# Order of two loads on ScalarE's queue: the first query weights ahead of x of group 0, in a two-layer cross attention on 8 cores

## The chip, the cores and the metric

One Trainium2 chip, 8 cores. Each core runs the same program on its own 8 of the 64 sequences; the cores do not talk to each other. The time is the device time of the slowest core in microseconds (us).

## What is computed

Layer 0 is two cross attentions of x (64 sequences of 128 rows by 256) over two side inputs of width 128, with layer norms ahead, added to x, and then a layer norm and a dense layer with a residual. Layer 1 is one more cross attention over the first side input.

```
q = ln(x1) @ Wq + bq;  k = ln(x2) @ Wk + bk;  v = ln(x2) @ Wv + bv      # a: ctx_512, v: fside
ctx = softmax(q k^T * scale) @ v;  out = ctx @ Wo + bo
output = out_a + out_v + x
x = ln(output) @ fc_W + fc_b + output
x = x + softmax((x Wq + bq)(y Wk + bk)^T * scale) (y Wv + bv) @ Wo + bo  # y: ctx_512
```

## The kernel before

A core's 8 sequences form 4 groups (g = 0 to 3) of two sequences (b). The side inputs of a group are YV[g], index a = 0 for ctx_512 and a = 1 for fside. Weights are folded on the chip first: C[a] centres and scales the keys' side, keys(a) makes KT[a] from Wk[a] and C[a], multiply_A(a) multiplies KT[a] with WqT[a] into AT[a], turn_A(a) transposes it and scale_A(a) gives A[a]. With A, the scores of group g are x normed, transposed (turn_x) and multiplied (queries), and then multiplied with the normed and transposed side inputs (turn_yv, scores).

Every engine's order of work is written out by hand, and semaphores are the only link between engines. There is no planner.

- TensorE: dummy products, keys(0), turn_b1, dummy products, multiply_A(0), keys(1), turn_x(0), turn_A(0), multiply_A(1), turn_x(1), turn_A(1), multiply_M, the queries of groups 0 and 1, turn_yv(0), and so on to turn_yv(2), queries(3, 0), queries(3, 1), turn_yv(3), scores(2) and the rest.
- VectorE: make_C(0), measure_x(0), scale_x(0), measure_x(1), scale_x(1), norm_x(0), norm_x(1), measure_yv(0), scale_yv(0), scale_A(1), ... Each measure_x(g) waits for x_loaded[g] (two BATCH_NORM_STATS2, L1059). norm_x (L1091) waits for a root that GpSimd takes. Later come bias_W (L1010), which waits for bo_row, invert_sums(0), and norm_fside(3) (L1100), which turn_yv(3) needs.
- ScalarE: three loads (L582 to L584: X[0], WqT[0], WqT[1]), warm_exp, make_C(1), copy_keys(0), copy_A(0), copy_keys(1), copy_xT(0), copy_A(1), copy_xT(1), scale_A(0), ...
- GpSimd: constants, roots of the variances, sum_bo (L302), which waits for the load of `row`, and then shift_yv(3).
- SP issues all other loads: first (Wk[0] with all column vectors, L246), X[1] (L247), second (Wk[1], L248), YV[0] (L249), key_w1, X[2], YV[1], value_w[0], X[3], YV[2], YV[3], value_w[1], value_w1, fcW, row (L260), turned, Y1T.

Products have one line for all (L665, in `product`), so they are told apart by their tiles: `C,first` is keys(0), `C,second` keys(1), `WqT,KT` multiply_A, `xT,A` queries. L764 is turn_x and turn_o, L778 turn_yv, L672 the dummy products.

Of the kernel before, what the change touches and what calls it, by code (L numbers as in the profile page):

```python
# [66 lines left out]
def build(nc, x, yv, y1T, rows, wk, wqT, values_w, layer1_keys_w, layer1_values_w, fc_w, turned_w, out):  # L67
    with ExitStack() as stack:
        def sb(name, shape, dt=F32):
            return stack.enter_context(nc.sbuf_tensor(name, shape, dt))  # L70

        def sem(name):
            return stack.enter_context(nc.semaphore(name))
# [9 lines left out]
        WqT = [sb(f"WqT{a}", [128, CE, DQ + 1]) for a in range(2)]  # L83
# [70 lines left out]
        WqT_loaded = [sem(f"WqT_loaded{a}") for a in range(2)]  # L154
# [262 lines left out]
        def _(act):  # L417
            def copy(dst, src, s, scale=1.0):
                act.activation(dst, src, ACT.Copy, scale=scale).then_inc(s, 1)  # L419
# [158 lines left out]
            def copy_ctx1(g):  # L578
                act.wait_ge(ctx1T_ready, g + 1)
                copy(c1T[g][:], bank[C1T_BANK[g]][:, 0:256], c1T_copied[g])  # L580

            act.dma_start(X[0][:].rearrange("p b d -> p (b d)"), x[0]).then_inc(x_loaded[0], 16)  # L582
            act.dma_start(WqT[0][:].rearrange("p e d -> p (e d)"), wqT[0]).then_inc(WqT_loaded[0], 16)
            act.dma_start(WqT[1][:].rearrange("p e d -> p (e d)"), wqT[1]).then_inc(WqT_loaded[1], 16)  # L584
            warm_exp()
            make_C(1)
# [811 lines left out]
```

## Time and profile before

| | us |
| --- | --- |
| median of 3 runs | 72.12 (71.76 to 72.16) |
| the profiled execution | 72.39 |
| its longest span, core 0 | 70.6 |
| its shortest span, core 1 | 68.9 |
| busy on core 0: TensorE products | 63.6 (90%) |
| busy on core 0: VectorE | 49.5 (70%) |
| busy on core 0: ScalarE | 40.3 (57%) |
| busy on core 0: GpSimd | 31.0 (44%) |
| moved by the DMA engines on core 0 | 7.57 MB |

The span is the time from the first to the last instruction of one core. The execution's own time has 1.79 us more than the longest span. Busy TensorE is the time with a product under way; a pause of 1 us at the start weighs as much as one at the end, though the share shows only their sum. The loads fill the DMA engines in the first 27 us, and later only the stores run.

### The profile page before, as it was taken

What the parts mean: (1) busy time and instruction counts of PE and PEld (TensorE: products, weight loads), DVE (VectorE), ACT (ScalarE), POOL (GpSimd) and SP (SyncE); (2) the same over time, 40 slices, a digit from 0 to 9 for tenths busy, and PEclk for the clock granted to TensorE, in tenths of its full rate; (3) what the DMA queues carried; (4) which work ended last, traced back from release to release, by engine and by line L of the source; (5) the groups of instructions that cost most, each with busy time, mean ns of one, the idle gap of its engine ahead of it and who ended that gap; (6) DMA issues with size and microseconds to landing.
All of it is one profiled execution on the core that took longest, in us unless ns stands there. A gap on an engine that the chain in (4) does not pass through costs nothing.

```text
span 70.6 us, 1405 instructions; the slowest of 8 cores (68.9 to 70.6 us)
## 1 busy us (share of the span) xinstructions
PE 63.6 (90%) x434; PEld 57.6 (82%) x434; DVE 49.5 (70%) x184; ACT 40.3 (57%) x128; POOL 31.0 (44%) x51
## 2 busy tenths in 40 slices
PE   4999698999989990999999999999999999999920
PEld 4979566989679961999799999999989897978900
DVE  0080957599998819354728999989989995887450
ACT  0733055884897939997999866025130486386200
POOL 5143211647297058957995180359987000000000
PEclk9999999999999999999999999999999999999999
DMA  0988989989999730000000000000000000002635
GB/s 3 261 115 214 288 283 319 319 286 320 247 300 299 245 149 21 0 0 0 0 9 0 0 0 0 0 0 5 0 0 0 0 14 0 0 0 75 222 124 173
DMA packets 3991, 7.57 MB, mean 107 GB/s; under 512 B 400, under 2 KB 1680, under 8 KB 3984
## 3 DMA queue, kind: packets, MB, share of 16 engines
q1 hardware_dynamic: 3552, 6.70, 31.4%
q10 hardware_dynamic: 432, 0.79, 4.6%
q8 instruction: 3, 0.05, 0.3%
q14 instruction: 4, 0.03, 0.2%
HBM read 6.44 MB, written 1.05 MB: 106 GB/s over the span
## 4 chain that ended last, share of the span: by engine, by line
PE 54%; DMA 21%; SPq 13%; DVE 5%; issue 2%; POOL 1%; DVEq 0%
DMA row<-in_all 21%; PE bank L665 10%; PE bank L658 5%; PE bank L808 5%; PE bank L660 5%; PE bank L659 5%; PE bank L865 3%; PE bank L848 3%; PE bank L859 3%; PE bank L836 3%; PE bank L764 3%; PE bank L795 3%; PE bank L801 2%; DVE X L1206 2%; SPq L252 2%; DVE yvn L1100 2%
## 5 line engine op out<-in xcount | busy, mean ns | idle before, releaser
L665 PE MATMUL bank<-xT,A 128*128 128x256 f32 x32 | 7.7, 383 | 0.3 <-ACT xT L419 0.3
L665 PEld LDWEIGHTS bank<-xT,A 128*128 128x128 f32 x32 | 5.8, 190 | 1.2 <-issue 0.6
L310 POOL TENSOR_TENSOR rstd<-wide_var,nhalf 128x4 f32<-128x4 f32 x4 | 4.2, 1055 | 4.7 <-DVE wide_var L1085 4.5
L542 ACT ACTIVATE prob<-bank,nmax 128x128 f32<-128x128 f32 x16 | 5.7, 383 | 0.0
L672 PE MATMUL bank<-zeros 128*128 128x128 f32 x22 | 4.6, 383 | 1.0 <-POOL zeros L282 1.0
L377 POOL TENSOR_TENSOR X<-O,bias_row 128x512 f32<-128x512 f32 x4 | 5.0, 1281 | 0.8 <-ACT bias_row L419 0.8
L419 ACT ACTIVATE xT<-bank 128x512 f32<-128x512 f32 x6 | 3.6, 593 | 2.7 <-PE bank L836 2.7
L672 PEld LDWEIGHTS bank<-zeros 128*128 128x128 f32 x22 | 4.3, 294 | 1.0 <-POOL zeros L282 1.0
L306 POOL TENSOR_TENSOR rstd<-wide_var,nhalf 128x2 f32<-128x2 f32 x4 | 2.9, 727 | 4.6 <-DVE wide_var L1069 4.6
L325 POOL TENSOR_TENSOR prob<-prob,ri 128x512 f32<-128x512 f32 x4 | 4.2, 1054 | 1.6 <-DVE ri L1141 1.6
L1206 DVE SCALAR_TENSOR_TENSOR X<-bank,ri,X 128x256 f32<-128x256 f32 x8 | 3.7, 483 | 1.7 <-PE bank L865 1.6
L658 PE MATMUL bank<-Whi,chi 128*128 128x256 f32 x16 | 4.8, 298 | 0.0
L658 PE MATMUL bank<-Fhi,hi 128*128 128x258 f32 x16 | 4.7, 294 | 0.0
L314 POOL TENSOR_TENSOR orstd<-out_var,nhalf 128x2 f32<-128x2 f32 x4 | 2.8, 703 | 4.1 <-DVE out_var L1165 4.1
L1059 DVE BATCH_NORM_STATS2 st<-X 128x6 f32<-128x256 f32 x8 | 3.0, 417 | 2.2 <-DMA X<-in_all 2.2
L660 PE MATMUL bank<-Fhi,lo 128*128 128x258 f32 x16 | 4.5, 284 | 0.0
L659 PE MATMUL bank<-Flo,hi 128*128 128x258 f32 x16 | 4.5, 283 | 0.0
L660 PE MATMUL bank<-Whi,clo 128*128 128x256 f32 x16 | 4.5, 280 | 0.0
L659 PE MATMUL bank<-Wlo,chi 128*128 128x256 f32 x16 | 4.5, 280 | 0.0
L808 PE MATMUL bank<-probT,yvn 128*128 128x128 f32 x32 | 4.4, 281 | 0.0
L795 PE MATMUL bank<-yvT,tT 128*128 128x128 f32 x32 | 4.2, 275 | 0.0
L808 PEld LDWEIGHTS bank<-probT,yvn 128*128 128x128 f32 x32 | 3.9, 191 | 0.4 <-DVE probT L1105 0.3
(149 smaller groups left out, 194.2 us busy)
## 6 DMA issues: line engine op xcount, KB each, us to landing
YV<-in_all SPq DMA_DIRECT2D x4, 256.0 KB, 9.8
X<-in_all SPq DMA_DIRECT2D x3, 256.0 KB, 9.9
value_w<-in_all SPq DMA_DIRECT2D x2, 384.0 KB, 9.9
out<-X SPq DMA_DIRECT2D x3, 256.0 KB, 2.2
row<-in_all SPq DMA_DIRECT2D x1, 640.0 KB, 14.7
WqT<-in_all ACTq DMA_DIRECT2D x2, 257.0 KB, 7.8
turned<-in_all SPq DMA_DIRECT2D x1, 512.0 KB, 15.4
Y1T<-in_all SPq DMA_DIRECT2D x1, 512.0 KB, 15.9
```

The source lines that it names most:

```text
L310: pool.tensor_tensor(rstd[g][:, PER:STATS], wide_var[g][:, PER:STATS], nhalf[:], ALU.pow).then_inc(yv_rooted, 1)
L325: pool.tensor_tensor(prob[g][:], prob[g][:], on_rows(ri[g][:], 4), ALU.mult).then_inc(prob_normed, 1)
L377: pool.tensor_tensor(X1[g][:, :, 0:DQ], O[g][:], twice(bias_row[:]), ALU.add).then_inc(o_biased, 1)
L542: last = act.activation(prob[g][:, j, :], bank[T_BANK[g]][:, 128 * j:128 * j + 128], ACT.Exp, bias=nmax[g][:, j:j + 1], scale=1.0, accum_o ...
L658: pe.matmul(dst, hi, rhi, start=first, stop=False)
L659: pe.matmul(dst, hi, rlo, start=False, stop=False)
L660: return pe.matmul(dst, lo, rhi, start=False, stop=last)
L665: last = pe.matmul(dst, lhsT, rhs, start=(k == 0), stop=(k == len(terms) - 1))
L672: pe.matmul(unused, zeros[:], zeros[:], start=True, stop=True)
L795: last = pe.matmul(bank[T_BANK[g]][:, at], tT[g][:, at], yvT[g][:, at], start=True, stop=True)
L808: last = pe.matmul(bank[CT_BANK[g]][:, part(a, b)], yvn[g][:, b, a, :], probT[g][:, part(a, b)], start=True, stop=True)
L1206: dve.scalar_tensor_tensor(out=X1[g][:, b, 0:DQ], in0=bank[PROJ1_BANK[g][b]][:, 0:256], scalar=ri1[g][:, b:b + 1], in1=X1[g][:, b, 0:DQ], ...
```

## The change

In ScalarE's queue the load of WqT[0] is issued ahead of the load of X[0]; WqT[1] stays third. In the one input array of each core, from which every load reads its part, the parts wqT0 and x0 trade places. Nothing else is changed.

```diff
-            act.dma_start(X[0][:].rearrange("p b d -> p (b d)"), x[0]).then_inc(x_loaded[0], 16)
             act.dma_start(WqT[0][:].rearrange("p e d -> p (e d)"), wqT[0]).then_inc(WqT_loaded[0], 16)
+            act.dma_start(X[0][:].rearrange("p b d -> p (b d)"), x[0]).then_inc(x_loaded[0], 16)
             act.dma_start(WqT[1][:].rearrange("p e d -> p (e d)"), wqT[1]).then_inc(WqT_loaded[1], 16)
...
-    order = ("wk0", "x0", "x1", "wqT0", "wk1", "wqT1", "yv0", ...
+    order = ("wk0", "wqT0", "x1", "x0", "wk1", "wqT1", "yv0", ...
```

## Rows read from the trace of the kernel before

**Rows 1.** Spans and mean granted TensorE clock of the cores.

```profile
core 0: 70.6 us, clock 1.000
...
core 4: 70.2 us, clock 1.000
...
core 7: 69.5 us, clock 1.000
```

**Rows 2.** Chain of waits of core 0: start us, us, what.

```profile
1.62 0.42 SPq L248
...
10.67 14.68 DMA row<-in_all
...
27.95 0.14 issue
...
40.59 0.44 PE bank L764 x4
```

**Rows 3.** DMA issues of core 0, with KB and median us to landing.

```profile
X<-in_all ACTq DMA_DIRECT2D x1, 256.0 KB, 3.1
...
second<-in_all SPq DMA_DIRECT2D x1, 128.0 KB, 7.5
```

**Rows 4.** Timeline of core 0, ScalarE's queue: start us, us, issue.

```profile
1.16 0.46 ACTq L583 DMA_DIRECT2D WqT<-in_all  x1
```

**Rows 5.** Timeline of TensorE, core 0: start us, us, instructions, [idle before <-releaser].

```profile
5.89 1.62 PE L672 MATMUL bank<-zeros 128*128 128x128 f32 x10
8.08 1.14 PE L665 MATMUL bank<-WqT,KT 128*128 128x257 f32 x4 [0.57 <-DMA WqT<-in_all]
9.24 0.68 PE L665 MATMUL bank<-C,second 128*128 128x128 f32 x4
9.76 0.60 PE L764 MATMUL bank<-ident,xn 128*128 128x128 f32 x4
...
10.73 1.11 PE L665 MATMUL bank<-WqT,KT 128*128 128x257 f32 x4 [0.15 <-ACT KT L442]
...
19.64 1.97 PE L665 MATMUL bank<-xT,A 128*128 128x256 f32 x8 [0.26 <-ACT xT L419]
...
24.11 0.60 PE L778 MATMUL bank<-ident,yvn 128*128 128x128 f32 x4
...
28.09 0.63 PE L778 MATMUL bank<-ident,yvn 128*128 128x128 f32 x4 [1.65 <-DVE yvn L1100]
```

**Rows 6.** Timeline of VectorE, core 0.

```profile
7.05 0.76 DVE L1059 BATCH_NORM_STATS2 st<-X 128x6 f32<-128x256 f32 x2 [1.94 <-DMA X<-in_all]
...
8.21 0.73 DVE L1091 TENSOR_SCALAR xn<-X,mv,rstd 128x256 f32<-128x256 f32 x2
```

**Rows 7.** Timeline of TensorE, core 7.

```profile
8.00 1.14 PE L665 MATMUL bank<-WqT,KT 128*128 128x257 f32 x4 [0.63 <-DMA WqT<-in_all]
...
9.85 0.63 PE L764 MATMUL bank<-ident,xn 128*128 128x128 f32 x4
...
10.81 1.11 PE L665 MATMUL bank<-WqT,KT 128*128 128x257 f32 x4
...
26.72 0.63 PE L778 MATMUL bank<-ident,yvn 128*128 128x128 f32 x4 [0.54 <-DVE yvn L1100]
```

**Rows 8.** Timeline of TensorE, core 4.

```profile
4.96 1.22 PE L665 MATMUL bank<-C,first 128*128 128x128 f32 x4 [1.06 <-DVE C L990]
...
8.97 1.52 PE L665 MATMUL bank<-WqT,KT 128*128 128x257 f32 x4
...
10.77 0.60 PE L764 MATMUL bank<-ident,xn 128*128 128x128 f32 x4
...
24.79 0.60 PE L778 MATMUL bank<-ident,yvn 128*128 128x128 f32 x4
...
27.66 0.63 PE L778 MATMUL bank<-ident,yvn 128*128 128x128 f32 x4 [0.55 <-DVE yvn L1100]
```

**Rows 9.** Line L583 on core 4, the load of WqT[0].

```profile
DMA to landing us min/median/max: 6.0/6.0/6.0
```

More of the change, by code:

```diff
@@ L580, in copy_ctx1 @@
                 copy(c1T[g][:], bank[C1T_BANK[g]][:, 0:256], c1T_copied[g])
+            act.dma_start(WqT[0][:].rearrange("p e d -> p (e d)"), wqT[0]).then_inc(WqT_loaded[0], 16)
             act.dma_start(X[0][:].rearrange("p b d -> p (b d)"), x[0]).then_inc(x_loaded[0], 16)
-            act.dma_start(WqT[0][:].rearrange("p e d -> p (e d)"), wqT[0]).then_inc(WqT_loaded[0], 16)
             act.dma_start(WqT[1][:].rearrange("p e d -> p (e d)"), wqT[1]).then_inc(WqT_loaded[1], 16)
@@ L1374 @@
     }
-    order = ("wk0", "x0", "x1", "wqT0", "wk1", "wqT1", "yv0", "layer1_keys_w", "x2", "yv1", "values_w0", "x3", "yv2", "yv3", "values_w1", "layer1_values_w", "fc_w", "rows", "turned_w", "y1T")
+    order = ("wk0", "wqT0", "x1", "x0", "wk1", "wqT1", "yv0", "layer1_keys_w", "x2", "yv1", "values_w0", "x3", "yv2", "yv3", "values_w1", "layer1_values_w", "fc_w", "rows", "turned_w", "y1T")
     def in_turn(core):
```

## The prediction

> **What bounds the kernel now.** I read the spans of the cores first [rows 1], then the chain of waits of the slowest, core 0 [rows 2], then the start of the kernel in order of time on three cores. The spans are to be seen against each other: core 0 sets the time with 70.6 us, core 4 is 0.4 behind it, core 7 another 0.7. The profiled execution took 72.39 us, so 1.79 lie outside the longest span. The median of the runs is 72.12, 0.27 less; I make the sum on the spans and move the result to the median.
>
> The chain on core 0 shows two halves. From turn_yv(3), at 28.09, TensorE works nearly without a pause until the last products, and the rest of the kernel is as long as that work: 70.6 - 28.09 = 42.5 on core 0, 70.2 - 27.66 = 42.5 on core 4, 69.5 - 26.72 = 42.8 on core 7 [rows 1, 5, 7, 8]. So the end is the start of turn_yv(3) plus a constant, and the question is what sets that start. There are two answers. One is the load of `row`: on core 0 it is issued at 10.67 and lands 14.68 later, at 25.35 [rows 2]; GpSimd adds bo_row, VectorE's bias_W waits for that with norm_fside(3) queued behind it, and TensorE starts at 28.09 after a wait of 1.65, 2.74 behind the landing [rows 5]. The other is the front, that is the work of TensorE, ScalarE and VectorE from the first keys on: on core 4 turn_yv(2) starts at 24.79 and turn_yv(3) 2.87 later, after a wait of only 0.55 [rows 8]. On core 0 turn_yv(2) starts at 24.11 [rows 5], so the front alone would have allowed 24.11 + 2.87 = 26.98. Core 0 has 28.09 - 26.98 = 1.11 us in hand before a later front is seen at all. Cores 4 and 7 have none; the front sets them.
>
> **The change part by part.** No byte and no instruction is added. Two issues on ScalarE's queue trade places, of 256 KB and 257 KB, and the two arrays trade places in the input. SP's queue issues what it did, in the same order, and `warm_exp` and `make_C(1)` still stand behind all three issues. I price the exchange of issues at 0 for ScalarE itself, as the two cost about the same.
>
> WqT[0] now takes the first place. X[0] lands 3.1 us after its issue there [rows 3], and as the next issue of that queue stands at 1.16 [rows 4], that is before 4.3. The weights should land then, instead of at the end of multiply_A(0)'s wait at 8.08 [rows 5]. What that gives: multiply_A(0) no longer waits 0.57 us for them and can start when the ten dummy products end, at about 7.5 instead of 8.08 [rows 5]. This gain of 0.6 goes nowhere: next on TensorE is keys(1), at 9.24, and its weights land 7.5 us after an issue at 1.62, so at 9.12 [rows 2, 3, 5]. multiply_A(0) at 7.5 would only make the wait behind it longer. On core 4 there is nothing to gain either: multiply_A(0) starts there at 8.97 without a wait, since TensorE still runs the work ahead of it [rows 8].
>
> X[0] now takes the second place, and this is the cost. I let it land where WqT[0] did, s = 8.08 on core 0 [rows 5]. On VectorE measure_x(0) and scale_x(0) stand ahead of the same steps for group 1, so both groups now run after s, where before only group 1 did. The step from the statistics of group 1 to the norm behind them takes 8.21 - 7.05 = 1.16 [rows 6]. With two groups one after the other norm_x(0) starts at s + 2.32, ends 0.73 later [rows 6], and TensorE follows 0.14 behind, the step from VectorE to TensorE in the chain [rows 2]. So turn_x(0) starts at s + 3.19 = 11.27 instead of 9.76, 1.51 later [rows 5]. GpSimd's root of group 0 lies beside measure_x(1). Behind turn_x(0) come turn_A(0) and multiply_A(1). Six transposes take 0.66, by four that take 0.44 [rows 2], so multiply_A(1) starts at 11.93 instead of 10.73, 1.20 later: the wait of 0.15 for the keys ahead of it and part of the pipeline's drain are gone [rows 5]. From there TensorE is full until 19.6, where it waits 0.26 for xT [rows 5]; that takes the delay to 0.94. turn_yv(2) comes at 24.11 + 0.94 = 25.05 and the front would allow turn_yv(3) at 27.92. The row landing still asks for 28.09. Core 0: **0**, with 0.17 in hand.
>
> Core 4: its front is late already, as TensorE stood 1.06 idle ahead of keys(0) and ran slowly until about 9.7 [rows 8]. X[0] would land at 1.16 + 6.0 = 7.16 [rows 4, 9], turn_x(0) could start at 10.35, and TensorE reaches it at 10.77 anyway [rows 8]. Core 4: **0**, it stays at 70.2, with 0.42 in hand.
>
> Core 7: its wait for WqT[0] ended at 8.00, so turn_x(0) comes at 11.19 instead of 9.85 and multiply_A(1) at 11.19 + 0.66 = 11.85 instead of 10.81, 1.04 later [rows 7]. Nothing takes that up: 26.72 becomes 27.76, the span 27.76 + 42.8 = 70.55 instead of 69.5. Core 7: **+1.04**, and it is still no longer than core 0.
>
> So the change makes the quick cores 1 us slower and leaves the slow ones, and the time is that of the slowest. On this execution the sum is 0: 70.6 before and after. In an execution where `row` lands early enough on every core, the slowest before is core 4 with 70.2, and after it is core 7 with 70.55 (core 0 would have 27.92 + 42.5 = 70.4): +0.35. Between 0 and +0.35 I take +0.2, as both kinds must occur and more cores now stand near the top: 72.12 + 0.2 = **72.3**.
>
> Bounds of what the trace doesn't show: X[0] in second place has no row. The earliest neighbour is core 4's 6.0 us after the issue, the latest the 7.5 of `second`, one place further on SP's queue [rows 3, 9]. By the first s is 7.2 on every core, core 7 ends at 69.7 and the change costs 0. By the second s is 8.66, core 0 gets 27.92 + 0.58 + 42.5 = 71.0 and core 7 70.55 + 0.66 = 71.2, +0.6 on this execution. I take the landing of WqT[0] itself, because it was measured for the same place, queue and nearly the same size on the same core.
>
> **The rivals.** (1) The front shows in full: x is late by the later bound and `row` early, so the slowest core goes from 70.2 to between 70.8 and 71.2: 72.12 + 0.8 = 72.9. For it speaks that core 4 and core 7 show the front at the end with no slack; against, that both bounds must fall together. Chance 0.22.
>
> (2) TensorE's clock falls in the new pauses. After the change the engine works from 7.5 to 8.6, pauses to 9.24, works half a us and pauses again to 11.27. The granted clock of every row here stays 1.00, but core 4 tells otherwise by its durations: after the pause of 1.06 the four products of keys(0) take 1.22 us, where the four of keys(1) take 0.68 on core 0, about the two levels of 1.2 and 2.4 GHz [rows 5, 8]. Core 4 stays slow for some 4.7 us, until about 9.7, which costs about half of that. If the pause ahead of turn_x(0) does the same, core 7 goes from 70.55 to about 72.5, and the time to 72.12 + 1.9 = 74.0. The later x lands, the longer the pause ahead of turn_x(0), about 1.5 us here; the point from which the clock gives way to it is in no row. Against it: core 0 pauses 1.65 us ahead of 28.09 and the four transposes behind take 0.63, the fast duration [rows 5]. That pause stands in full work, though, not between short bursts. Chance 0.12. The Trainium skill, "TensorE: Matmul & The Clock Gate", section "HAM oscillation", tells of a kernel whose bursts of matmuls were shorter than the waits for data between them and which fell back to the low clock at each wait. By that rule this rival would be the forecast; the core 0 pause is the row against it.
>
> (3) Faster: `row` lands earlier on core 0, as the only load that binds it, because the two exchanged arrays stand otherwise in memory. Half a us earlier makes the slowest 70.55 or less, and with an x that lands early (s of 7.2) 70.2: 72.12 - 0.4 = 71.7. Nothing in the queues supports it, since all bytes ahead of `row` are the same. Chance 0.08.
>
> (4) The exchange doesn't do what it says: the queue's loads share the same engines and both still land where they did. Then the time is 72.1. Against it: the load in first place lands before 4.3, its neighbour of equal size at 8.08 [rows 3, 5]. Chance 0.04.
>
> **How the numbers follow.** The forecast, 72.3 with its own range of 72.0 to 72.6, has 0.54. About 0.5%, 0.36 us, is what a measurement of this kernel can tell from no change; that is the band for the chances. Within it fall four in five of the forecast's cases, rival 4 and a little of rival 1: 0.50. Slower holds the rest of the forecast, most of rival 1 and rival 2: 0.41. Faster: rival 3, 0.09. The range reaches from 71.8, below which part of rival 3 lies, to 73.1, which takes in rival 1 and leaves out rival 2.
>
> **What would show each step.** The wait of multiply_A(0) for WqT should be gone and the statistics of group 0 should wait for X until about 8 on core 0; turn_x(0) near 11.2 on cores 0 and 7 and unmoved near 10.8 on core 4; multiply_A(1) some 1.1 later on the quick cores. Core 0 should still wait for `row` ahead of turn_yv(3), at 28.1, and core 7's span should be within 0.2 of core 0's. Products of twice the duration behind turn_x(0) would prove rival 2. A slowest core without any wait for `row`, 71 us or longer, would prove rival 1. The prediction is wrong at its root if the spans behind turn_yv(3) are no longer constant.

## The result, and the profile after

| | before | after |
| --- | --- | --- |
| median of all executions, 20 each | 72.05 us | 73.32 us |
| lowest | 71.33 | 72.0 |
| highest | 73.69 | 79.76 |
| ratio of undisturbed executions, 95% interval | | 1.0106 (1.0071 to 1.0141) |
| profiled execution | 72.39 | 72.0 |
| its longest span | 70.6 (core 0) | 70.2 (core 3) |

The kernel is 1.1% slower, about 72.05 x 1.0106 = 72.8 us. The ratio leaves out executions that lie more than 1.5% above the kernel's fastest, or in which one half of the chip is slower at a lower clock, and as the sections below show, this takes away part of what the change itself causes: of the 20 executions after, eight are left, five of them with a core at the lower clock that is described below. Over all executions the loss is 1.27 us.

The profiled execution of after is one of the quick ones and doesn't show the loss. Its spans, by core, with the mean granted clock of TensorE:

```profile
core 0: 70.1 us, clock 1.000
core 1: 70.0 us, clock 1.000
core 2: 69.9 us, clock 1.000
core 3: 70.2 us, clock 1.000
core 4: 69.6 us, clock 1.000
core 5: 69.9 us, clock 1.000
core 6: 69.7 us, clock 0.996
core 7: 69.9 us, clock 0.999
```

Before, they reached from 68.9 to 70.6, with gaps of a us between quick and slow cores [rows 1]. Now all lie within 0.6. The quick cores have lost their lead. Core 1, the quickest before, shows how. Its timeline of TensorE after the change (start us, us, instructions, idle before and its releaser):

```profile
6.67 1.03 PE L665 MATMUL bank<-WqT,KT 128*128 128x257 f32 x4
8.44 0.68 PE L665 MATMUL bank<-C,second 128*128 128x128 f32 x4 [0.73 <-DMA second<-in_all]
10.60 0.63 PE L764 MATMUL bank<-ident,xn 128*128 128x128 f32 x4 [1.48 <-DVE xn L1091]
11.07 0.38 PE L705 MATMUL bank<-ident,AT 128*128 128x128 f32 x2
11.29 1.03 PE L665 MATMUL bank<-WqT,KT 128*128 128x257 f32 x4
...
27.12 0.63 PE L778 MATMUL bank<-ident,yvn 128*128 128x128 f32 x4 [0.54 <-DVE yvn L1100]
```

multiply_A(0) no longer waits for its weights, where core 0 and core 7 waited 0.57 and 0.63 [rows 5, 7]. But the engine then waits 0.73 for `second` and 1.48 for x. The same core on VectorE shows why x is late:

```profile
7.44 0.75 DVE L1059 BATCH_NORM_STATS2 st<-X 128x6 f32<-128x256 f32 x2 [3.46 <-DMA X<-in_all]
...
8.59 0.75 DVE L1059 BATCH_NORM_STATS2 st<-X 128x6 f32<-128x256 f32 x2
...
9.73 0.73 DVE L1091 TENSOR_SCALAR xn<-X,mv,rstd 128x256 f32<-128x256 f32 x2
```

Two groups of statistics follow each other behind the landing at 7.44, and turn_x(0) comes 10.60 - 7.44 = 3.16 after it. On core 3, now the slowest, the late x costs nothing:

```profile
5.05 1.23 PE L665 MATMUL bank<-C,first 128*128 128x128 f32 x4 [1.15 <-DVE C L990]
...
9.06 1.42 PE L665 MATMUL bank<-WqT,KT 128*128 128x257 f32 x4
10.31 0.61 PE L665 MATMUL bank<-C,second 128*128 128x128 f32 x4
10.76 0.60 PE L764 MATMUL bank<-ident,xn 128*128 128x128 f32 x4
```

It is core 4 of before over again, to 0.1 us [rows 8]: a pause ahead of keys(0), slow products behind it, and turn_x(0) at 10.8 without a wait.

What is missing from this profile stands in the spans and mean clocks of the other executions. Three of the 20, one row each, core 0 to core 7:

```
73.46 us  spans 70.3 69.3 68.9 69.8 70.9  71.6  70.0  71.2   clock 1.0 1.0 1.0   1.0   0.976 0.976 1.0   0.976
72.99 us  spans 69.4 70.1 71.2 69.2 69.7  69.5  69.9  69.3   clock 1.0 1.0 0.976 1.0   1.0   1.0   1.0   0.995
74.02 us  spans 70.2 69.9 70.7 69.5 70.2  69.3  72.2  69.8   clock 1.0 1.0 0.976 1.0   1.0   0.993 0.976 1.0
```

A mean of 0.976 turns up in 16 of the 20 executions. The cores at 0.970 to 0.977 have a mean span of 71.24, those at 0.99 and more 69.89. In 14 of the 16 the slowest core is one of them. The median time is 73.34 with such a core and 72.31 in the four executions without; one of these four took 73.55, with a core of 71.7 at full clock. The execution of 79.76 also has four cores at 0.824 to 0.863 that took 75.9 to 78.0; they are in neither mean, and no run here explains them. This is the clock of TensorE, the second rival of the prediction. From here on theory A holds that the change costs twice, once by a later x and once by that drop; theory B, that a late x explains all of it.

### The profile page after: what moved, and what is told of

Same layout as the page of the kernel before. It is cut to its first block, busy times and chain, and to the rows that moved or that the text cites. A ratio compares the mean times of both kernels' runs of the same rounds, so it can differ in the third digit from the quotient of the medians.

```text
span 70.2 us, 1405 instructions; the slowest of 8 cores (69.6 to 70.2 us)
## 1 busy us (share of the span) xinstructions
PE 64.1 (91%) x434; PEld 58.5 (83%) x434; DVE 49.3 (70%) x184; ACT 40.2 (57%) x128; POOL 30.9 (44%) x51
## 4 chain that ended last, share of the span: by engine, by line
PE 78%; ACT 6%; DMA 6%; DVE 5%; issue 1%; DVEq 0%
PE bank L665 26%; DMA first<-in_all 6%; PE bank L658 6%; PE bank L808 5%; PE bank L660 5%; PE bank L659 5%; PE bank L764 4%; PE bank L865 3%; PE bank L672 3%; PE bank L848 3%; PE bank L859 3%; PE bank L836 3%; PE bank L795 3%; PE bank L801 2%; DVE X L1206 2%; PE bank L778 2%
## 5 line engine op out<-in xcount | busy, mean ns | idle before, releaser
L672 PE MATMUL bank<-zeros 128*128 128x128 f32 x22 | 5.3, 428 | 1.0 <-POOL zeros L282 1.0
L672 PEld LDWEIGHTS bank<-zeros 128*128 128x128 f32 x22 | 4.9, 331 | 1.0 <-POOL zeros L282 1.0
## 6 DMA issues: line engine op xcount, KB each, us to landing
value_w<-in_all SPq DMA_DIRECT2D x2, 384.0 KB, 11.2
```

Of the source, the lines that this page charges most:

```text
L672: pe.matmul(unused, zeros[:], zeros[:], start=True, stop=True)
```

## The experiments

### The changed kernel again

There is no edit.

> The changed kernel once more, for the clock and span of every core in every execution. Theory A (the clock of TensorE falls in the pauses ahead of turn_x(0)): most executions hold one or more cores whose granted clock is below 1 (0.976 or so) over the whole span, these cores are 1 to 1.5 us longer than the others, and the time is 72.8 to 73.4; cores at 1.000 end at 69 to 70.7. Theory B (the front shows in full because x of group 0 is late, the clock has no part): the longest span doesn't go with the clock, cores at 1.000 reach 71 and more, the time is 72.6 to 73.

Measured: 74.31 (73.76 to 75.55) beside 73.38 for before on the same chip. This chip lowers the clock in both kernels, to 0.81, on pairs of cores at a time, here on cores 0 and 1 for some 15 us. In the row of the granted clock each digit is one of 40 slices of the span, in tenths of the full clock. Core 0:

```profile
PEclk9999999999988888888999999999999999999999
```

So a drop must be read against the other core of the pair. In 5 of the 7 executions a core stands 0.013 or more below its neighbour, 11 cores in all, and they are 1.7 us longer than the neighbour. In 23 executions of before on this chip there is none. Core 7 shows both levels, the deep one in slices 7 to 9 of 1.78 us each, just behind turn_x(0), which starts at 10.29 after waits of 1.21 and 1.01:

```profile
PEclk9999996589999888999999999999999999999999
```

That goes with theory A. The times I gave (72.8 to 73.4) missed, as the chip was slower for both kernels.

### The two halves of the change

`queue_only` and `layout_only`:

```diff
# queue_only
-            act.dma_start(X[0]...)
             act.dma_start(WqT[0]...)
+            act.dma_start(X[0]...)
```

```diff
# layout_only
-    order = ("wk0", "x0", "x1", "wqT0", ...
+    order = ("wk0", "wqT0", "x1", "x0", ...
```

> Only the two issues on ScalarE's queue trade places; the input array stays as before. Theories A and B: as the changed kernel, 0.7 to 1.3 us above before. A third theory (the order in memory makes loads slower, not their order on the queue): as before, 72.1.

> Only the two parts of the input array trade places; the issues stay as before. Theories A and B: as before, 72.0 to 72.2, within 0.2. The memory theory: 72.8 or more.

Measured: the queue alone gives 73.8 against 73.38, ratio 1.0163 (1.0074 to 1.0252), with 14 cores in 8 of 12 executions 0.013 or more below their neighbour and 1.4 us longer than it. The layout alone gives 73.51 against 73.38 in 6 executions, and no such core. The order on the queue is what costs; the order in memory has no effect that these runs show, though six executions on this chip would not show one of a few tenths of a us. Its profile holds something else. On core 2, the slowest, TensorE waits for `row` ahead of turn_yv(3), as core 0 of before did, and for as long:

```profile
27.33 0.75 PE L778 MATMUL bank<-ident,yvn 128*128 128x128 f32 x4 [1.65 <-DVE yvn L1100]
27.88 1.91 PE L795 MATMUL bank<-yvT,tT 128*128 128x128 f32 x8
```

The granted clock is 0.50 from 27.8 to 31.2 (0.81 before and behind), while core 0 of before stayed at 1.00 there. With a mean of 0.946 beside 0.954 this core doesn't stand out by the 0.013 of the comparison in pairs, which can thus miss a drop on this chip.

### x late, the weights too

```diff
# late_x and late_x2, against before
             make_C(0)
+            dve.wait_ge(WqT_loaded[0], 16)
             measure_x(0)
```

> The kernel before, with the statistics of group 0 on VectorE also made to wait for the load of WqT[0]: x of group 0 is used as late as after the change, but WqT[0] still lands late too, so multiply_A(0) starts at 8.1 and the pause ahead of turn_x(0) is shorter by 0.6 us of work. Theory A: the clock falls on fewer cores than after the change, the time is between before and after, 72.3 to 72.9. Theory B (lateness of x alone): the full cost, 0.7 us or more above before, with all clocks at 1.

> The kernel before with the statistics of group 0 held until the load of WqT[0] has landed, once more, on another chip than the first time if chance has it. x of group 0 is used as late as after the change, the weights come late as before. Theory A (the change costs twice: late x some 0.4 to 0.5 us, the half clock the rest): 0.3 to 0.6 above before, and no core drops its clock. Theory B (late x is the whole cost): 0.7 to 1.0 above before. My forecast on record (the quick cores lose their lead only): 0.2 above.

Measured on the chip with the 0.81: 73.66 against 73.38, ratio 1.0019 (0.9943 to 1.0094), which tells nothing. On another chip: ratio 1.0053 (1.0007 to 1.0099), 0.4 us. Over all executions the medians there are 72.49 and, for before, 72.66, but this chip lowers the clock to 0.81 too, and before met that more often: 23 of its 35 executions have a core below 0.985, of `late_x2` 1 of 12. No core of the 24 executions stands 0.013 or more below its neighbour. On the first chip drops can hide from this; on the second no core has a mean between 0.960 and 0.986. TensorE on core 1 of the second run:

```profile
7.86 1.14 PE L665 MATMUL bank<-WqT,KT 128*128 128x257 f32 x4 [0.99 <-DMA WqT<-in_all]
8.94 0.68 PE L665 MATMUL bank<-C,second 128*128 128x128 f32 x4
11.01 0.63 PE L764 MATMUL bank<-ident,xn 128*128 128x128 f32 x4 [1.38 <-DVE xn L1091]
```

The wait for x is here as after the change, and the engine is idle for 0.99 + 1.38 = 2.37 us in this stretch, even a little more than core 1 of after with 0.73 + 1.48 = 2.21. But multiply_A(0), a us of products, stands at 7.9 and not at 6.7, so that 1.8 us of work lie between the two pauses and not 0.7. Cores at full clock end at 69.96 on average, after the change at 69.89. So this half is the later x, and it is worth about 0.4 us (0.05 to 0.7 by the interval), theory A's first term.

### The changed kernel on a chip with a steady clock

There is no edit here either.

> The changed kernel a third time, as the neighbour on the same chip of the runs beside it. Theory A (TensorE drops to half its clock for a few us behind the pauses ahead of turn_x(0)): two thirds or more of the executions hold a core whose mean clock is 0.024 below that of its pair, and such a core is about 1.1 us longer; the time is 0.7 to 1.0 us above before. Theory B (late x alone): the same time, but no such link of clock and span.

Measured: 73.46 against 72.08, ratio 1.0108 (1.0039 to 1.0177), as the first result. Nine cores in 4 of 7 executions stand at 0.976, with a mean span of 71.46; the 43 at 0.99 and more have 69.90. (The other four cores belong to one execution of 80.6 us and stand at 0.823 to 0.837, again without an explanation.) The drops are rarer than the two thirds I expected. In the 23 executions of before beside it all 184 cores are at 0.99 or more, with a mean of 69.24. The profile caught the drop on cores 0 and 1. Core 0, TensorE:

```profile
6.89 1.03 PE L665 MATMUL bank<-WqT,KT 128*128 128x257 f32 x4
8.62 0.68 PE L665 MATMUL bank<-C,second 128*128 128x128 f32 x4 [0.70 <-DMA second<-in_all]
10.58 0.63 PE L764 MATMUL bank<-ident,xn 128*128 128x128 f32 x4 [1.28 <-DVE xn L1091]
11.05 0.50 PE L705 MATMUL bank<-ident,AT 128*128 128x128 f32 x2
11.35 1.92 PE L665 MATMUL bank<-WqT,KT 128*128 128x257 f32 x4
13.06 1.06 PE L764 MATMUL bank<-ident,xn 128*128 128x128 f32 x4
```

And the same stretch by windows. The first figure behind the window's length is the time in which TensorE was busy, and the third from the end is the granted clock:

```profile
6.00:8.00 2.00, 1.92 (x14) 1.47 (x12) 0.58 (x2) 0.16 (x2) 0.00 (x0) 1.00 0.99 277
8.00:10.00 2.00, 0.68 (x4) 0.52 (x4) 1.86 (x10) 0.97 (x3) 0.83 (x2) 1.00 0.98 314
10.00:12.00 2.00, 1.42 (x8) 1.35 (x9) 1.72 (x8) 0.60 (x1) 0.68 (x1) 0.79 0.92 298
12.00:14.00 2.00, 2.00 (x8) 1.53 (x8) 0.78 (x7) 0.39 (x1) 1.01 (x1) 0.50 1.04 308
14.00:16.00 2.00, 2.00 (x14) 1.95 (x13) 1.38 (x6) 1.55 (x5) 0.40 (x2) 0.85 0.97 301
```

Between 8 and 10 TensorE works only 0.68 of 2 us, and from 11.2 to 14.6 it is granted half its clock, 1.2 instead of 2.4 GHz. turn_x(1) takes 1.06 instead of 0.60, multiply_A(1) 1.92 instead of the 1.11 of before [rows 5].

### Holding the early products back

```diff
# after_held, against after
             warm_clock(5, bank[7][:, 0:128])
+            pe.wait_ge(x_loaded[0], 16)
             multiply_A(0)
```

> The changed kernel, with TensorE made to wait for x of group 0 ahead of multiply_A(0), so that the products that the early weights allow start no earlier than before. x is as late as in the changed kernel. Theory A: the work stands closer to turn_x(0), hardly any core drops its clock, and the time is that of the run with late x alone, 0 to 0.4 above before. Theory B: as the changed kernel, 0.7 to 1.0 above before, since x is as late.

Measured: 72.6 against 72.08, ratio 1.0057 (1.0024 to 1.009), and the drop on none of 96 cores. One wait more, which gives away all that the change had made earlier, and the kernel is 0.9 us quicker over all executions than its unchanged form on the same chip. Theory B falls: x is as late as before this edit. The ratios alone don't settle this, as the intervals of 1.0108 and 1.0057 overlap; the drops do, on 9 of 56 cores without the wait and on 0 of 96 with it. The full-clock mean is 69.95, beside 69.96 in `late_x2`. What is left is late x, and at times very late. Core 4 of its profile, the slowest with 71.4 us, on VectorE and on TensorE:

```profile
9.25 0.75 DVE L1060 BATCH_NORM_STATS2 st<-X 128x6 f32<-128x256 f32 x2 [3.66 <-DMA X<-in_all]
```

```profile
12.41 0.63 PE L764 MATMUL bank<-ident,xn 128*128 128x128 f32 x4 [1.56 <-DVE xn L1092]
```

x lands at 9.25 here, behind the late bound of the prediction (8.66), and turn_x(0) follows 3.16 later. Two more of the 12 executions have a core as long, 71.5 us at full clock; whether x was as late there, their spans don't tell.

### Filling the pauses

```diff
# after_filled, against after
             multiply_A(0)
+            warm_clock(3, bank[7][:, 0:128])
             keys(1)
+            warm_clock(5, bank[7][:, 0:128])
             turn_x(0)
```

```diff
# moved_fill, against after
-            warm_clock(5, bank[7][:, 0:128])
             multiply_A(0)
             keys(1)
+            warm_clock(5, bank[7][:, 0:128])
             turn_x(0)
```

> The changed kernel, with 3 dummy products behind multiply_A(0) and 5 behind keys(1), 16 matmuls of 0.11 us, 1.8 us in all at the full clock. Theory A: no core drops its clock any more. On cores that reach turn_x(0) late anyway the dummies stand in the way and cost up to 1.8 us, so the time need not fall: 0.3 to 1.5 above before, with no drops. Theory B: as many drops as in the changed kernel or none in both, and the time 1 to 2 above before.

> The changed kernel, with the 5 dummy products ahead of multiply_A(0) moved behind keys(1): no work added. multiply_A(0) runs at about 6 instead of 7.3, and the dummies stand in the pause ahead of turn_x(0). Theory A: fewer drops than in the changed kernel, the time 0 to 0.6 above before. Theory B: no change against the changed kernel, 0.7 to 1.0 above before.

Each dummy product stands in the trace as two matmuls, so the five of `warm_clock(5)` are the x10 of a timeline.

Measured: filled, 73.36 against 72.08, ratio 1.0193 (1.0153 to 1.0233), and no drop on 48 cores. The dummies hold the clock and cost more than the drops did, as they stand in the way on cores whose TensorE is late anyway: on core 3 of its profile turn_x(0) starts at 12.47, on core 3 of after at 10.76. Moved, 72.86 over all, ratio 1.0045 (1.0009 to 1.008), with six cores at 0.971 to 0.976 in 5 of 12 executions. On core 0 the gap has only moved forward:

```profile
5.99 1.11 PE L665 MATMUL bank<-WqT,KT 128*128 128x257 f32 x4
9.22 1.14 PE L665 MATMUL bank<-C,second 128*128 128x128 f32 x4 [2.12 <-DMA second<-in_all]
10.15 2.34 PE L672 MATMUL bank<-zeros 128*128 128x128 f32 x10
```

The ten dummies at the end take 2.34 instead of 1.28: the clock is at 0.50 from 9.5 on. Here too the work placed early left a hole behind it.

### A kernel that beats both

The prediction named two things that hold the slowest core of before: the load of `row`, and the slow start of cores like core 4, which pause ahead of keys(0). Both can be taken away in the kernel before. The wait for W_biased is needed because values(1) overwrites the bank that bias_W reads.

```diff
# row_free and both; GpSimd, VectorE, TensorE
-            sum_bo()
             shift_yv(3)
+            sum_bo()
...
-            bias_W()
             invert_sums(0)
             norm_fside(3)
             largest(1)
+            bias_W()
...
             turn_probs(0)
+            pe.wait_ge(W_biased, 1)
             values(1)
```

```diff
# warm8 and both; TensorE
-            warm_clock(6, bank[7][:, 0:128])
+            warm_clock(8, bank[7][:, 0:128])
             keys(0)
```

> The kernel before with bo_row behind shift_yv(3) on GpSimd and bias_W behind norm_fside(3) and largest(1) on VectorE, so that turn_yv(3) doesn't hang on the load of row. If row binds the slowest core in a good part of the executions, as it does core 0 in the profile of before, the time falls by 0.1 to 0.4. If another core's front is as late in nearly all of them, it stays within 0.1.

> The kernel before with 8 instead of 6 dummy products ahead of keys(0), which fill the first 0.94 us of TensorE's wait for the load of first on the cores where that lands late. If the slow front of these cores comes from a clock that rises late because of this pause, the longest spans shrink by up to 1 us and the time falls by 0.2 to 0.8; the quick cores start keys(0) up to 0.8 later, which their wait for WqT[0] takes up. If the pause has no part in it: 0 to +0.5.

> The two last edits together. If each frees other cores, the time falls by more than either alone, to 71.2 to 71.6 where before stands at 72.1; if the dummies do nothing, as the run without the wait for row.

Measured, beside before with 72.66 over all executions on this chip:

```
           all executions   ratio (95% interval)         mean span, cores at 0.991 and more
before     72.66                                          69.34
row_free   72.47            1.0027 (0.996 to 1.0094)      69.23
warm8      71.62            0.9956 (0.99 to 1.0011)       69.16
both       71.47            0.9927 (0.9877 to 0.9976)     68.88
```

The first column is no measure of the edits: 23 of the 35 executions of before have a core below 0.985, 3 of the 12 of `warm8` and of `both`, and 9 of the 12 of `row_free`. By the ratio neither edit alone shows a gain, as both intervals reach past 1. Together they gain 0.7%, 0.5 us. Core 2, the longest of the combined kernel with 69.5 us:

```profile
0.98 3.78 PE L672 MATMUL bank<-zeros 128*128 128x128 f32 x16 [0.98 <-POOL zeros L282]
4.55 1.06 PE L665 MATMUL bank<-C,first 128*128 128x128 f32 x4
5.41 0.78 PE L677 MATMUL bank<-ident,b_rep 128*128 128x128 f32 x4
6.02 1.28 PE L672 MATMUL bank<-zeros 128*128 128x128 f32 x10
7.88 1.14 PE L665 MATMUL bank<-WqT,KT 128*128 128x257 f32 x4 [0.58 <-DMA WqT<-in_all]
```

TensorE doesn't pause ahead of keys(0), the second group of dummies runs fast (1.28 for ten), and multiply_A(0) starts at 7.88, 1.1 us ahead of core 4 of before [rows 8]. It isn't so on every core: on cores 3 and 6 of the same profile keys(0) still takes 1.23 and 1.22. That the dummies help by an earlier rise of the clock is therefore likely and not shown.

## Why the prediction was right and where it wasn't

The forecast was 72.3, a small loss, with x on the quick cores as its cause. That mechanism is confirmed, but it is only the smaller part of the loss. The four executions without a drop have a median of 72.31; that this is the forecast to 0.01 is luck, as they are four, between 72.0 and 73.55, and the late x by itself measured 0.4 and not 0.2. The undisturbed comparison gives 72.8, inside the range up to 73.1, while the median of all, 73.32, lies above it. That 72.8 lies inside is luck in part too: late x accounts for 0.4 of its 0.75 us, and five of the eight executions behind it hold a core with the lower clock, which the forecast left out.

**X[0] lands where WqT[0] did, s = 8.08.** Too late by about half a us. In the profile of after X[0] lands between 6.84 and 7.64 on the eight cores. So turn_x(0) comes at 10.80 on core 7, where I had 11.19, and at 10.59 without a wait on core 0, where I had 11.27. Core 7 ends at 69.9, not at 70.55.

**The gain of 0.6 that goes nowhere.** Confirmed: multiply_A(0) starts at 6.67 on core 1 behind the dummies, and the wait appears ahead of keys(1), 0.73. I called that wait harmless. It isn't: where the clock fell in the profiles of the changed kernel, this wait stood ahead of the burst. Holding the products back took the drops away.

**turn_x(0) 3.19 behind the landing.** Measured 3.16 on core 1 and on core 4 of `after_held`. multiply_A(1) 0.66 behind it: measured 11.29 - 10.60 = 0.69.

**The slow cores keep their time.** Confirmed, core 3 of after beside core 4 of before.

**The end is the start of turn_yv(3) plus a constant.** 70.0 - 27.12 = 42.9 on core 1, against 42.5 to 42.8 before.

**`row` binds core 0.** In the profile of after every core starts turn_yv(3) after a wait of 0.54, the value of the front, so `row` binds none; before, cores 1 and 2 waited for it too, 0.78 and 1.58. Removing it from the path gained nothing measurable alone. Its landing differs between executions, 25.35 on core 0 before and 23.1 after, and I had built the 0 at the lower end of the sum on one that was late.

**Late x, +0.2 taken between 0 and +0.35.** Probably too small: `late_x2` and `after_held` give 1.0053 and 1.0057, 0.4 us, though the interval of `after_held` begins at 0.17 and doesn't rule 0.2 out. Its place as a cost to quick cores is right, 69.24 to 69.95 on average. Its tail is what I took for rival 1, with x landing at 9.25 where I had set 8.66 as the latest.

**The clock stays up in the new pauses, rival 2 with 0.12.** This is the step that failed. The drop occurs in 16 of 20 executions, so it belonged into the forecast. I let one row stand against it, core 0's pause of 1.65 us in the middle of full work [rows 5], though I had noted myself that the new pauses stand between short bursts. The row was weak in itself, too: the same pause of 1.65 at the same place, on core 2 of `layout_only`, did end in half the clock. One pause that kept the clock is no proof that the next one will. The Trainium skill, "TensorE: Matmul & The Clock Gate", section "HAM oscillation", tells of a kernel whose bursts were shorter than the waits between them and that fell back to the low clock at each wait. The runs agree in part: the clock was halved from 11.2 to 14.6 us on core 0 of `again2`, behind a burst of 0.68 us between waits of 0.70 and 1.28. But the waits that the section shows are of about 3 to 5 us, and here shorter ones were enough; and the clock didn't fall at each such place, as core 1 of after shows. Its price was too high in turn. I had 1.9 us, from the 4.7 us in which core 4 started slowly, half of which would even be 2.35; a drop lasts 3.4 us here, and a dropped core is 71.24 - 69.89 = 1.35 longer.

I had also misread core 4. Its slow keys(0) was no clock that fell in the pause of 1.06. Core 1 of the same profile has the same pause and a fast keys(0):

```profile
0.98 2.93 PE L672 MATMUL bank<-zeros 128*128 128x128 f32 x12 [0.98 <-POOL zeros L282]
4.97 0.71 PE L665 MATMUL bank<-C,first 128*128 128x128 f32 x4 [1.06 <-DVE C L990]
```

On both cores the twelve dummies ahead of the pause take 2.93, 0.24 each, where ten take 1.28 later. TensorE was slow from its first product on, and on core 4 it had not yet become fast. The row shows a start, not a fall.

What stays open is which pause tips the clock. Core 1 of after idles 0.73 and 1.48 and keeps it, core 0 of `again2` idles 0.70 and 1.28 and loses it. One thing differs: how early TensorE had become fast. On the three cores of the changed kernel whose profile holds the drop (cores 0 and 1 of `again2`, core 7 of `again`) keys(0) took 0.71, 0.71 and 0.84; on cores 1 and 5 of after, which idle as long and keep the clock, it took 1.22. Three cores are too few to call that the cause. Rival 3, `row` landing earlier by the new layout, isn't borne out: `row` did land earlier in the profile of after, but in that of `layout_only` it landed at 25.5 on core 1, and in that of `late_x2`, with the old layout, nowhere later than 24.1.

## What to carry to other kernels

Work that becomes possible earlier is worth nothing where the next product waits for something else, and it can cost, as it leaves a hole in TensorE's work that may be paid for at half clock afterwards. With several cores the lead of the quick ones isn't free either, because a different core is the slowest in each execution. Look at the spans and clocks of all cores in many executions, as one profile may hold none of the loss.

## What the runs showed of the hardware

Idle time of 2.0 to 2.2 us in two pieces around a burst of 0.7 us was followed by a fall of TensorE from 2.4 to 1.2 GHz, for 3.4 us on core 0 of `again2`, on some cores and in some executions and not in others. No core shows it in the 24 executions of `late_x2` and `after_held`, whose profiles have pauses as long or longer around a burst of 1.8 us. A single pause of 1.65 us in full work kept the clock on core 0 of before and, from a clock of 0.81, ended in 0.50 for 3.4 us on core 2 of `layout_only`. At the start the mean granted clock reads 1.00 although products take twice as long (1.06 for four transposes on core 4 of before, 0.60 later), so there only durations tell. And two of the chips lowered the clock to 0.81 in both kernels, on pairs of cores at a time, for 3 to 15 us; before took 73.38 on the one that did it most, and 72.08 on a chip where it didn't occur.
